# A post-norm decoder layer on one core: loads moved behind the first takes, another order of the stages, and normalisations applied by ScalarE

## The chip, the cores and the metric

The kernel runs on one core of a Trainium2 chip. The metric is the device time of one execution in microseconds (us). TensorE multiplies matrices, VectorE, ScalarE and GpSimd work on tiles, and SyncE only issues transfers (DMAs). In the rows PE is TensorE, PEld its weight loads, DVE is VectorE, ACT is ScalarE, POOL is GpSimd, SP is SyncE; a name with a q at its end (SPq, ACTq) is that engine's instruction queue.

## What is computed

Four batches of 256 rows of 128 numbers pass through self-attention, cross-attention and a small network, each followed by a residual sum and a layer normalisation without gain:

```python
x = layernorm(x + attn(x))          # latent attention, 16 heads of 8, causal
x = layernorm(x + xattn(x, ctx))    # keys: 512 context rows, then the 256 own rows (causal)
x = layernorm(x + ffn(x))           # 64 inputs, each through its own 1 -> 16 -> 1 net
def layernorm(x): return (x - mean(x)) / sqrt(var(x) + 1e-5)
```

## The kernel before

**Units and steps.** Eight units are worked on: unit u below 4 is the self-attention of batch u (kind 1), unit 4 + b the cross-attention of batch b (kind 2). Each unit has four groups of four heads, so there are 32 steps, 0 to 31. A step has three streams of work. S stages (`score`, L1022) make scores on TensorE only to find each row's maximum: four per step of kind 1, twelve per step of kind 2, eight of them over the context keys; VectorE reduces each from its bank (L869, L871), combines them (L876), and GpSimd splits the maximum into three bf16 parts (L709 to L715). A `shift` stage turns these into rows of negative maxima (PE L1097, ScalarE L801), and a `rows` stage sends them by two small DMAs (L599) into spare rows of the queries; steps of kind 1 send them from ScalarE's queue, steps of kind 2 from SyncE's. T stages (`score_pair`, L1036) then make the scores again, transposed and with the maximum already subtracted, ScalarE takes the exponential (L774), and `pv` stages (L1086) multiply by the values. Causal masks are added on TensorE from the tiles `neg` and `negT` (L1018) or applied by GpSimd afterwards (L724). `drain` copies the heads out (ScalarE L782), and `norm` (PE L1106, DVE L914, L917) divides by the sum.

**Split, put, take.** Queries and keys are used as three bf16 parts. A `qk` stage of a unit (PE L1129, L1130) or an `m` stage of a batch's context keys (L1135) makes them in f32; ScalarE takes the high part (L789), VectorE the rest (L886), and GpSimd the mid and low parts (L607 to L609, L732 to L735); for unit 0 VectorE does these too. Then SyncE stores the parts to DRAM (`put`, L633 to L641), waits until they have landed, and reads them back in another layout (`take`, two DMAs: L655 for `qk`, L660 for `km`). The S stages of a unit start only when its take has landed. SyncE's queue runs in order: while it waits for a put to land, what is queued behind it waits too, the rows of kind 2 among it. The split buffers `spl` and `left` are a ring of `SPL` = 3.

**Normalisations.** There are twelve: `ln1`, `wo` and `mo` for each batch. VectorE adds the residual into the one tile `res` and makes mean and variance (L849, L852); GpSimd adds epsilon (L739) and raises to the power of -1/2 (L742); VectorE applies `(res - mean) * rstd` in two instructions of 128 x 128 (L905). Behind `ln1` comes `x1T`, the transposed input of unit 4 + b; behind `wo` come `x2T`, `s`, `hid`, `g` and `mo` (the network, called MLP in the planner). The next normalisation waits until the last was applied (`res_free`, L841).

**The order.** `schedule()` (L157) is a planner that runs before the kernel is built. It simulates the engines with the costs in `COST`, `PE_COST`, `ACT_COST` and so on, takes at each point the stage that can start soonest (ties by ranks such as `p_late`, `p_mlp`), and so writes one list of stages; each engine goes through that list in order, and semaphores join them. `LATE` names stages that need nothing of the attention (splits, values) with the first step whose S stages must have been reached before they may be placed: in the kernel before `qk` 3 from step 6, `m` 0 from step 2, `m` 3 from step 20. `s_ahead` and `t_ahead` say how far S and T may run ahead of VectorE and ScalarE. In the order that it gives, the eight units' takes are spread over the first half of the kernel.

**The start.** Weights are folded on TensorE (L953) behind matmuls on a zero tile (`keep_warm`, L958), the folded weights are copied out by ScalarE and VectorE, VectorE then blanks key rows (L591) and makes the bf16 identity tiles (L836, L838). SyncE loads the weights, and behind the put of the first split it issues the loads of `ctxT` (1 MB), `x` (512 KB) and the biases (L643 to L645). `m` 0 waits for `ctxT`, `ln1` 0 for `x`, the first biased copy of a normalised row (L749) for the biases.

## Time and profile before

| | us |
|---|---|
| median of the runs (293.07 and 293.66) | 293.37 |
| the profiled execution | 289.13 |
| its span, from the first to the last instruction | 287.3 |
| TensorE busy | 242.1 (84%) |
| VectorE busy | 194.5 (68%) |
| ScalarE busy | 159.9 (56%) |
| GpSimd busy | 99.8 (35%) |

The durations and waits below come from the one profiled execution. A busy share is a mean over stages with different limits, and a busy TensorE need not be at its peak, as the ends of its matmuls are modelled. The windows view gives busy time by stretch and the clock that TensorE was granted there, 1.00 for 2.4 GHz and 0.50 for 1.2 GHz. The chain of waits follows back from the last instruction what released each step. The timeline lists instructions in order of time, runs of equal ones merged.

### The profile page before, as it was taken

To read this page: it belongs to the slowest core of one execution; us is meant where nothing else is said; L and a number is where in the kernel's file an instruction comes from. 1 tells how busy PE (TensorE), PEld (TensorE's weight loads), DVE (VectorE), ACT (ScalarE), POOL (GpSimd) and SP (SyncE) were. 2 spreads that over 40 slices of the span, in tenths; PEclk is the share of its full clock that TensorE was granted. 3 is DMA by queue.
4 is the path that set the end of the run, shared out by engine and by line. 5 is a ranking of instruction groups with operands and counts; after the bars stand their busy time and mean duration, and the time that the engine had idled before them with its cause. 6 is when DMAs were issued, how large, how long until landed. Compare 5 with 4: busy or idle time off the path is not lost.

```text
span 287.3 us, 13772 instructions
## 1 busy us (share of the span) xinstructions
PE 242.1 (84%) x5973; PEld 144.6 (50%) x5973; DVE 194.5 (68%) x429; ACT 159.9 (56%) x367; POOL 99.8 (35%) x250
## 2 busy tenths in 40 slices
PE   8920487699957999999998699999999999999882
PEld 6710345367534647574554265545654465545651
DVE  1830397676234596979999358999889997842652
ACT  1400026355524277668786328888678858879230
POOL 8750075435331252334463002422224212531131
PEclk9985599789965799999999579999999999999998
DMA  4169996000896036454569300000000000000000
GB/s 149 56 186 325 252 224 136 9 7 33 267 230 131 14 116 113 120 107 121 107 212 182 57 3 3 5 7 7 3 5 3 5 4 5 2 5 22 22 18 18
DMA packets 22716, 23.66 MB, mean 82 GB/s; under 512 B 1472, under 2 KB 20224, under 8 KB 22528
## 3 DMA queue, kind: packets, MB, share of 16 engines
q1 hardware_dynamic: 22224, 22.55, 31.2%
q8 instruction: 47, 0.77, 1.2%
q10 hardware_dynamic: 432, 0.23, 0.3%
q14 instruction: 13, 0.11, 0.1%
HBM read 12.62 MB, written 9.96 MB: 79 GB/s over the span
## 4 chain that ended last, share of the span: by engine, by line
PE 46%; DVE 23%; DMA 11%; SPq 7%; issue 6%; ACT 3%; POOL 2%; ACTq 1%; POOLq 0%; DVEq 0%
PE psum L1011 14%; PE psum L1086 11%; DVE pm L869 11%; DMA qk<-scr_qk 5%; DVE pm L871 5%; PE psum L1106 5%; DMA qk<-shift_rows 4%; PE psum L1018 3%; PE psum L958 3%; DMA scr_m<-spl 2%; PE psum L1135 2%; PE psum L1173 1%; ACT probs L774 1%; ACTq L599 1%; PE psum L1165 1%
## 5 line engine op out<-in xcount | busy, mean ns | idle before, releaser
L774 ACT ACTIVATE probs<-psum 128x512 f32<-128x512 f32 (+1 forms) x256 | 120.6, 553 | 38.6 <-PE psum L1011 20.4
L1011 PE MATMUL psum<-qk 51*32 51x128 bf16 (+3 forms) x2048 | 64.0, 270 | 27.1 <-DMA qk<-scr_qk 19.8
L871 DVE TENSOR_REDUCE pm<-psum 128x3 f32<-128x384 f32 x128 | 63.6, 550 | 32.4 <-PE psum L1018 32.1
L869 DVE TENSOR_REDUCE pm<-psum 128x1 f32<-128x512 f32 x128 | 79.1, 681 | 6.5 <-PE psum L1011 6.5
L1086 PE MATMUL psum<-probs,v 128*9 128x256 f32 (+1 forms) x1024 | 66.3, 371 | 2.4 <-issue 1.8
L1011 PEld LDWEIGHTS psum<-qk 48*32 48x32 bf16 (+1 forms) x2048 | 35.7, 97 | 52.2 <-DMA qk<-scr_qk 20.3
L1011 PE MATMUL psum<-qk,km 51*32 51x256 bf16 x1024 | 37.9, 278 | 2.8 <-DMA qk<-shift_rows 2.4
L724 POOL TENSOR_SCALAR_AFFINE_SELECT probs<-probs 128x512 f32<-128x512 f32 x32 | 20.3, 640 | 56.8 <-ACT probs L774 56.6
L1011 PE MATMUL psum<-km,qk 48*32 48x512 bf16 x512 | 35.7, 393 | 0.2
L1086 PEld LDWEIGHTS psum<-probs,v 128*9 128x9 f32 x1024 | 22.9, 91 | 24.8 <-issue 12.6
L1018 PE MATMUL psum<-neg,unit_b 64*32 64x256 bf16 x512 | 31.8, 312 | 0.0
L709 POOL CAST max_s<-maxima 128x8 bf16<-128x8 f32 x32 | 6.1, 191 | 62.3 <-DVE maxima L876 62.3
L789 ACT ACTIVATE spl<-psum 128x512 bf16<-128x512 f32 x12 | 7.2, 597 | 33.6 <-PE psum L1135 26.7
L1011 PEld LDWEIGHTS psum<-qk,km 51*32 51x32 bf16 x1024 | 15.3, 92 | 18.7 <-issue 5.4
L801 ACT ACTIVATE shift_rows<-psum 12x256 bf16<-12x256 f32 x32 | 11.5, 367 | 17.2 <-PE psum L1097 17.0
L1018 PE MATMUL psum<-negT,unit_b 64*32 64x256 bf16 x256 | 16.3, 301 | 0.0
L1106 PEld LDWEIGHTS psum<-wa_sb,headsT 128*128 128x128 f32 x128 | 15.3, 195 | 2.1 <-DVE pm L871 1.2
L958 PE MATMUL psum<-warm 128*128 128x256 bf16 x97 | 15.0, 303 | 1.2 <-DVE warm L826 1.2
L1011 PEld LDWEIGHTS psum<-km,qk 48*32 48x32 bf16 x512 | 12.1, 92 | 7.4 <-DVE pm L869 2.2
L1106 PE MATMUL psum<-wa_sb,headsT 128*128 128x36 f32 x128 | 15.7, 280 | 0.1
L1018 PEld LDWEIGHTS psum<-neg,unit_b 64*32 64x32 bf16 x512 | 14.2, 104 | 0.0
L782 ACT ACTIVATE headsT<-psum 128x256 f32<-128x256 f32 x32 | 12.0, 374 | 3.3 <-issue 2.3
(98 smaller groups left out, 264.1 us busy)
## 6 DMA issues: line engine op xcount, KB each, us to landing
qk<-scr_qk SPq DMA_DIRECT2D x16, 384.0 KB, 6.5
scr_qk<-spl SPq DMA_DIRECT2D x8, 384.0 KB, 2.6
scr_qk<-spl SPq DMA_DIRECT2D x24, 128.0 KB, 3.6
km<-scr_m SPq DMA_DIRECT2D x8, 384.0 KB, 6.3
scr_m<-spl SPq DMA_DIRECT2D x4, 384.0 KB, 3.0
ctxT_sb<-ctxT SPq DMA_DIRECT2D x1, 1024.0 KB, 6.2
scr_m<-spl SPq DMA_DIRECT2D x4, 256.0 KB, 3.0
wb_sb<-wb SPq DMA_DIRECT2D x1, 642.0 KB, 5.6
```

The costliest lines, as they stand in the source:

```text
L724: nc.gpsimd.affine_select(out=tile, in_=tile, compare_op=ALU.is_ge, fill=0.0, base=0, pattern=[[0, 2], [0, 2], [1, P]], channel_multiplier ...
L774: nc.scalar.activation(probs[:, ring % PRING, r, 0:cols], bank_of(s)[:, 0:cols], ACT.Exp, scale=SCALE).then_inc(exp_done, 1)
L782: nc.scalar.activation(headsT[:, t % (2 * NG), :], heads[:, 0:T], ACT.Copy).then_inc(drained, 1)
L789: nc.scalar.activation(parts_of(s)[0], m, ACT.Copy).then_inc(split_high, 1)
L801: last = nc.scalar.activation(shift_rows[:, t % ROWBUFS, :], m[0:PARTS * HG, 0:T], ACT.Copy, scale=-1.0)
L869: nc.vector.tensor_reduce(pm[:, place, 1 + 4 * qt:2 + 4 * qt], m, axis=AX.X, op=ALU.max).then_inc(reduced, 1)
L871: nc.vector.tensor_reduce(pm[:, place, 2:5], own_blocks(m), axis=AX.X, op=ALU.max).then_inc(reduced, 1)
L958: nc.tensor.matmul(m[:, 0:T], warm[:, 0:P], warm[:, 0:T], start=True, stop=True)
L1011: last = nc.tensor.matmul(o[STRIP * c:STRIP * (c + 1)], lhs[:, STRIP * c:STRIP * (c + 1)], rhs, start=start, stop=stop, skip_group_check=True)
L1018: last = nc.tensor.matmul(o[STRIP * c:STRIP * (c + 1)], half(unit_b, r, HALF), half(rows, r, HALF)[:, c, :, :], start=False, stop=True, sk ...
L1086: last = nc.tensor.matmul(heads[STRIP * j:STRIP * j + HS + 1, q0:T], v, weights, start=(k == 0), stop=(k == len(key_tiles(t)) - 1))
L1106: last = nc.tensor.matmul(m[:, n * cols:(n + 1) * cols], headsT[:, at, qt * P:(qt + 1) * P], used_rows, start=True, stop=True)
```

## The change

`ctxT` is loaded behind the take of the second split, `x` and the biases behind the take of the third. The bf16 identity tiles are made by ScalarE between its copies of folded weights. `apply` moves from VectorE to ScalarE as an activation with a scale and an offset per row; GpSimd makes the offset, with two more small instructions for each normalisation. The blanking of the first `km` moves behind the maxima of step 0. `neg` and `negT` are stored once and read twice; half of the first zero-tile matmuls go; the split ring has six places. The planner gets other costs, ranks and `LATE` steps, so the order of all stages changes; the network's stages lose most of their penalty (`p_mlp`), and a batch's `mo` may not precede a waiting `wo` 3.

```diff
-SPL = 3
+SPL = 6
-BLANK_AFTER = (2, 4, 6)
+BLANK_AFTER = (0, 2, 4, 6)
-LATE = [(("qk", 0), 0), (("qk", 1), 0), (("v1", 0), 0), (("qk", 2), 0), (("v1", 1), 0),
-        (("m", 0), 2), (("vm", 0), 4), (("qk", 3), 6), (("m", 1), 8), (("vm", 1), 10), (("m", 2), 16), (("vm", 2), 17),
-        (("m", 3), 20), (("vm", 3), 21)]
+LATE = [(("qk", 0), 0), (("qk", 1), 0), (("v1", 0), 1), (("qk", 2), 2), (("v1", 1), 4), (("m", 0), 4), (("vm", 0), 5),
+        (("qk", 3), 9), (("m", 1), 9), (("vm", 1), 10), (("m", 2), 17), (("vm", 2), 20), (("m", 3), 26),
+        (("vm", 3), 23)]
-COST = {"start": 9000, "s_ahead": 3000, "t_ahead": 1300, ... "gap": 350, ... "pv_hold": 400,
-        "p_misc": 0.0, "p_late": 1.0, "p_mlp": 4.0, "p_behind": 0.5, "p_pv": 2.5, "p_pv_on": 1.0, "p_row": 0.5, "p_switch": 0.3}
+COST = {"start": 7500, "s_ahead": 2200, "t_ahead": 1700, ... "gap": 500, ... "pv_hold": 200,
+        "p_misc": 0.0, "p_late": 1.0, "p_mlp": 0.5, "p_behind": 2.0, "p_pv": 2.2, "p_pv_on": 2.5, "p_row": 0.0, "p_switch": 2}
...
-SP_COST = {"put_qk": 1800, "put_m": 1400, ... "put_lands": 2300, "take_lands": 2300, "rows": 900,
+SP_COST = {"put_qk": 1800, "put_m": 1300, ... "put_lands": 3000, "take_lands": 3500, "rows": 900,
@@ schedule
+        if what == "mo" and n < B - 1 and ("wo", B - 1) in chain:
+            return NEVER
-            done[s] = run("dve", r, DVE_COST["apply"]) + 60
+            done[s] = run("act", r + 60, ACT_COST["apply"]) + 60
@@ SyncE
-                    if i == 0:
-                        sp.dma_start(ctxT_sb[:, :], ctxT).then_inc(ctxT_in, 16)
-                        sp.dma_start(x_sb...).then_inc(x_in, 16)
-                        sp.dma_start(bias_sb...).then_inc(bias_in, 16)
...
+                        if i == 1:
+                            sp.dma_start(ctxT_sb[:, :], ctxT).then_inc(ctxT_in, 16)
+                        elif i == 2:
+                            sp.dma_start(x_sb...).then_inc(x_in, 16)
+                            sp.dma_start(bias_sb...).then_inc(bias_in, 16)
@@ GpSimd
-            ones_under_memory(0)
...
+                    nc.gpsimd.tensor_scalar_mul(minus_mean[:, :], moments[:, :, 0], -1.0).then_inc(pool_step, 1)
+                    steps += 2
+                    pool.wait_ge(pool_step, steps)
+                    nc.gpsimd.tensor_tensor(rstd[:, :], vpe[:, :], minus_half[:, :], ALU.pow).then_inc(pool_step, 1)
                     steps += 1
                     pool.wait_ge(pool_step, steps)
+                    nc.gpsimd.tensor_tensor(offset[:, :], minus_mean[:, :], rstd[:, :], ALU.mult).then_inc(rstd_ready, 1)
@@ ScalarE
             fold_out(1, w1[:, 0, :])
+            act.wait_ge(wa_in, 16)
+            act.wait_ge(unit_ready, 1)
+            nc.scalar.activation(ident_b[:, :], ident, ACT.Copy).then_inc(ident_ready, 1)
+            for r in range(2):
+                nc.scalar.activation(half(unit_b, r, STRIP), ..., ACT.Copy).then_inc(ident_ready, 1)
             fold_out(4, w1[:, 1, :])
...
+                elif what == "apply":
+                    act.wait_ge(rstd_ready, ln_no[s[1:]] + 1)
+                    for i in range(QT):
+                        last = nc.scalar.activation(x1[:, b, i, :], res[:, i, :], ACT.Identity, bias=offset[:, i:i + 1],
+                                                    scale=rstd[:, i:i + 1])
@@ VectorE
-            dve.wait_ge(wa_in, 16)
-            nc.vector.tensor_copy(ident_b[:, :], ident).then_inc(ident_ready, 1)
-            for r in range(2):
-                nc.vector.tensor_copy(half(unit_b, r, STRIP), ...).then_inc(ident_ready, 1)
...
-                elif what == "apply":
-                    dve.wait_ge(rstd_ready, ln_no[s[1:]] + 1)
-                    for i in range(QT):
-                        last = nc.vector.tensor_scalar(x1[:, b, i, :], res[:, i, :], moments[:, i, 0:1], rstd[:, i:i + 1],
-                                                       ALU.subtract, ALU.mult)
@@ TensorE
-                    keep_warm(2, bank(n)[:, half_bank * T:(half_bank + 1) * T])
+                    keep_warm(1, bank(n)[:, half_bank * T:(half_bank + 1) * T])
```

## Rows read from the trace of the kernel before

**Rows 1.** Windows: per engine busy us and instructions, TensorE's granted clock, DMA, GB/s.

```profile
...
16.30:32.50 16.20, 0.00 (x0) 0.00 (x0) 0.72 (x2) 0.00 (x0) 3.75 (x6) 0.59 0.98 278
78.50:82.20 3.70, 0.37 (x5) 0.09 (x2) 0.18 (x1) 1.54 (x5) 1.90 (x3) 0.77 1.11 196
82.20:97.00 14.80, 12.59 (x341) 7.41 (x341) 8.38 (x19) 4.95 (x12) 2.35 (x12) 0.50 0.62 139
155.20:162.30 7.10, 3.35 (x84) 1.18 (x64) 2.73 (x7) 2.36 (x5) 1.54 (x6) 0.77 0.76 134
162.30:170.00 7.70, 7.69 (x140) 3.86 (x140) 5.30 (x9) 4.09 (x9) 0.64 (x1) 0.55 0.01 3
180.00:250.00 70.00, 68.92 (x2029) 37.18 (x2022) 64.48 (x132) 55.01 (x125) 22.01 (x60) 1.00 0.02 5
...
```

**Rows 2.** Timeline 8 to 14 us: start, duration, engine, operation, count, [idle before].

```profile
...
8.82 0.50 ACT L759 ACTIVATE w<-psum 128x128 f32<-128x128 f32 x2 [1.37 <-PE psum L953]
...
9.36 3.06 DVE L836 CAST ident_b<-wa_sb 128x128 bf16<-128x128 f32 x1
...
10.54 0.60 ACT L789 ACTIVATE spl<-psum 128x512 bf16<-128x512 f32 x1 [1.22 <-PE psum L1130]
...
13.87 0.69 DVE L886 TENSOR_TENSOR left<-psum,spl 128x512 f32<-128x512 f32 x1
...
```

**Rows 3.** Timeline 15 to 33 us: SyncE's DMA issues, first score matmuls.

```profile
...
15.85 0.33 SPq L633 DMA_DIRECT2D scr_qk<-spl  x1
...
17.94 0.50 SPq L643 DMA_DIRECT2D ctxT_sb<-ctxT  x1
...
19.61 0.74 SPq L633 DMA_DIRECT2D scr_qk<-spl  x1
...
23.47 1.74 SPq L655 DMA_DIRECT2D qk<-scr_qk  x2
...
32.59 0.55 PE L1011 MATMUL psum<-qk 48*32 48x128 bf16 x16 [16.39 <-DMA qk<-scr_qk]
...
```

**Rows 4.** DMA issues by line: count, KB each, median us to landing.

```profile
...
ctxT_sb<-ctxT SPq DMA_DIRECT2D x1, 1024.0 KB, 6.2
...
```

**Rows 5.** Tile qk: time from issue to landing of its large transfers.

```profile
...
DMA to landing us min/median/max: 4.6/6.5/9.8
```

**Rows 6.** Timeline of TensorE, 65 to 83 us.

```profile
...
65.36 0.70 PE L1129 MATMUL psum<-xT_sb,w 128*128 128x256 f32 x2
...
82.24 0.55 PE L1011 MATMUL psum<-qk 48*32 48x128 bf16 x16 [3.38 <-DMA qk<-scr_qk]
...
```

**Rows 7.** Chain of waits, 141 to 191 us: start, duration, what.

```profile
...
141.16 0.88 PE psum L1135 x2
...
148.95 4.62 DMA scr_m<-spl
...
155.24 7.03 DMA qk<-shift_rows
...
183.66 0.18 DVE maxima L876
...
190.58 0.18 DVE maxima L876
...
```

**Rows 8.** Groups by line and form: count, busy us, mean ns, idle before.

```profile
...
L905 DVE TENSOR_SCALAR x_sb<-res,moments,rstd 128x128 f32<-128x128 f32 x24 | 7.7, 361 | 6.5 <-POOL rstd L742 6.5
L591 POOL MEMSET km<- 128x2048 f32 x4 | 7.2, 1808 | 0.0
...
L711 POOL TENSOR_TENSOR max_left<-maxima,max_s 128x8 f32<-128x8 f32 x32 | 6.5, 203 | 2.6
...
L805 ACT ACTIVATE xT_sb<-psum,wb_sb 128x256 f32<-128x256 f32 x5 | 2.4, 474 | 6.9 <-PE psum L1173 3.6 <-PE psum L1159 3.3
L809 ACT ACTIVATE xT_sb<-psum 128x256 f32<-128x256 f32 x6 | 2.3, 384 | 5.6 <-PE psum L1120 5.6
...
```

**Rows 9.** Timeline of the tail.

```profile
...
269.09 1.30 PE L1165 MATMUL psum<-xT_sb,wb_sb 17*128 17x256 f32 x16
...
```

More of the change, by code:

```diff
@@ L72 @@
 LATE_STEP = dict(LATE)
-COST = {"start": 9000, "s_ahead": 3000, "t_ahead": 1300, "slack": 60, "lat": 200, "switch": 110, "load": 90,
-        "window": 0, "borrow": 400, "gap": 350, "fill": 115, "filled": 0.6, "pv_soon": 300, "pv_few": 1, "pv_left": 3, "pv_hold": 400,
-        "p_misc": 0.0, "p_late": 1.0, "p_mlp": 4.0, "p_behind": 0.5, "p_pv": 2.5, "p_pv_on": 1.0, "p_row": 0.5, "p_switch": 0.3}
+COST = {"start": 7500, "s_ahead": 2200, "t_ahead": 1700, "slack": 60, "lat": 200, "switch": 110, "load": 90,
+        "window": 0, "borrow": 400, "gap": 500, "fill": 115, "filled": 0.6, "pv_soon": 300, "pv_few": 1,
+        "pv_left": 3, "pv_hold": 200, "p_misc": 0.0, "p_late": 1.0, "p_mlp": 0.5, "p_behind": 2.0, "p_pv": 2.2,
+        "p_pv_on": 2.5, "p_row": 0.0, "p_switch": 2}
@@ L77 @@
 PE_COST = {"pv": 430, "pv_half": 225, "shift": 120, "norm": 1050, "x1T": 220, "yT": 220, "x2T": 220, "qk": 880,
            "m": 880, "v1": 900, "vm": 900, "v2": 450, "wo": 450, "s": 430, "hid": 440, "g": 900, "mo": 450}
-ACT_COST = {"T512": 525, "T256": 290, "shift": 370, "drain": 390, "x1T": 330, "yT": 330, "x2T": 330, "qk": 530, "m": 530,
-            "v1": 540, "vm": 540, "v2": 340, "s": 400, "g": 400, "hid": 530, "rows": 900}
-DVE_COST = {"S512": 610, "S384": 480, "comb": 200, "norm": 700, "x1T": 400, "yT": 400, "x2T": 400, "qk": 660, "m": 660,
-            "v1": 650, "vm": 650, "v2": 410, "s": 420, "g": 420, "hid": 610, "ln1": 1300, "wo": 1300, "mo": 1300, "apply": 700,
+ACT_COST = {"T512": 477, "T256": 265, "shift": 264, "drain": 264, "x1T": 264, "yT": 264, "x2T": 264, "qk": 480, "m": 480,
+            "v1": 480, "vm": 480, "v2": 264, "s": 430, "g": 430, "hid": 480, "rows": 900, "apply": 530}
@@ L83 @@
+DVE_COST = {"S512": 598, "S384": 465, "comb": 95, "norm": 850, "x1T": 340, "yT": 340, "x2T": 340, "qk": 600, "m": 600,
+            "v1": 600, "vm": 600, "v2": 340, "s": 400, "g": 400, "hid": 600, "ln1": 1450, "wo": 1450, "mo": 1450,
             "low": 900}
-POOL_COST = {"hilo": 1100, "causal": 680, "rstd": 1250, "after": 950, "low": 1700}
-SP_COST = {"put_qk": 1800, "put_m": 1400, "take_qk": 900, "take_m": 900, "put_lands": 2300, "take_lands": 2300, "rows": 900,
+POOL_COST = {"hilo": 1100, "causal": 600, "rstd": 1320, "after": 870, "low": 1950}
@@ L86 @@
+SP_COST = {"put_qk": 1800, "put_m": 1300, "take_qk": 900, "take_m": 900, "put_lands": 3000, "take_lands": 3500, "rows": 900,
            "rows_land": 2200}
@@ L396, in schedule @@
         waiting = [s for s in chain if s[0] not in MISC and ready(s) < NEVER]
+        assert best or waiting, "the order of the stages has no way on"
         if best:
@@ L462, in decoder_layer @@
         rstd = sb("rstd", [P, QT])
+        minus_mean = sb("minus_mean", [P, QT])
+        offset = sb("offset", [P, QT])
         x1b = sb("x1b", [P, B, QT, C])
@@ L761, in _ @@
             fold_out(1, w1[:, 0, :])
+            act.wait_ge(wa_in, 16)
+            act.wait_ge(unit_ready, 1)
+            ident = wa_sb[:, WA["ident"]:WA["ident"] + P]
+            nc.scalar.activation(ident_b[:, :], ident, ACT.Copy).then_inc(ident_ready, 1)
+            for r in range(2):
+                nc.scalar.activation(half(unit_b, r, STRIP), half(ident, r, STRIP)[:, HALF * r:HALF * r + STRIP],
+                                     ACT.Copy).then_inc(ident_ready, 1)
             fold_out(4, w1[:, 1, :])
@@ L789, in _ @@
                     nc.scalar.activation(parts_of(s)[0], m, ACT.Copy).then_inc(split_high, 1)
+                elif what == "apply":
+                    kind_, b = s[1], s[2]
+                    act.wait_ge(rstd_ready, ln_no[s[1:]] + 1)
+                    for i in range(QT):
+                        last = nc.scalar.activation(x1[:, b, i, :], res[:, i, :], ACT.Identity, bias=offset[:, i:i + 1],
+                                                    scale=rstd[:, i:i + 1])
+                    last.then_inc({"ln1": x1_ready, "wo": x2_ready, "mo": x3_ready}[kind_], 1)
                 elif what == "rows" and rows_on_act(s[1]):
@@ L900, in _ @@
                     row_moments()
-                elif what == "apply":
-                    kind_, b = s[1], s[2]
-                    dve.wait_ge(rstd_ready, ln_no[s[1:]] + 1)
-                    for i in range(QT):
-                        last = nc.vector.tensor_scalar(x1[:, b, i, :], res[:, i, :], moments[:, i, 0:1], rstd[:, i:i + 1],
-                                                       ALU.subtract, ALU.mult)
-                    last.then_inc({"ln1": x1_ready, "wo": x2_ready, "mo": x3_ready}[kind_], 1)
                 elif s in dve_no:
@@ L1017, in mask @@
                 for c in range(HG):
-                    last = nc.tensor.matmul(o[STRIP * c:STRIP * (c + 1)], half(unit_b, r, HALF), half(rows, r, HALF)[:, c, :, :],
+                    last = nc.tensor.matmul(o[STRIP * c:STRIP * (c + 1)], half(unit_b, r, HALF), half(rows, r, HALF)[:, c, :].unsqueeze(1).to_broadcast([HALF, 2, P]),
                                             start=False, stop=True, skip_group_check=True)
```

22 lines of the change are left out of this document (9 added, 13 removed).

## The prediction

> **What bounds the kernel now.** I read the windows first, because a mean over the span hides three bad stretches [rows 1]. From 16.3 to 32.5 us TensorE does nothing. From 78.5 to 82.2 it is busy for 0.37 of 3.70 us, and in the 14.8 us behind that the granted clock is 0.50, the lower level (1.2 GHz), after an engine that had stood still. From 155.2 to 162.3 it is busy for 3.35 of 7.10 us, and the next 7.7 us are granted 0.55. From 180 to 250 nothing is left: TensorE 68.92 and VectorE 64.48 of 70 us at full clock. So what can be won lies in the waits of the first 170 us, each with its slow stretch behind it, and a little in VectorE's work later.
>
> Next I asked what ends each wait. The timeline of the start shows VectorE making the identity tiles for over 3 us, while the high part of the first split is there at 10.54 + 0.60 = 11.14 and VectorE's share of it starts at 13.87 [rows 2]. SyncE then issues the first put at 15.85, the three loads from 17.94 to 19.61, another put, and the first take only at 23.47; the first scores start at 32.59 [rows 3]. The second wait ends with the take of `qk` 3, whose matmuls ran at 65.36 and whose scores start at 82.24 [rows 6]. In the third, the chain of waits shows SyncE held for 4.62 us by a put of `m` 3 and then a row transfer of 3 KB that takes 7.03 us behind two takes [rows 7].
>
> **The change, part by part.** The sum is against the profiled execution, 289.13 us (span 287.3 and 1.8 around it); the median of the runs is 293.37, 1.47% more, and I scale by that at the end.
>
> **Identity tiles on ScalarE.** VectorE keeps both blankings of key rows and loses the casts, so its first subtraction can start at about 11.2 instead of 13.87: 2.7 us earlier. ScalarE's three copies fall in its idle 1.37 us before 8.82, one copy of that size being some 0.25 to 0.3 us [rows 2]; the cost taken is nothing, and 0.8 us if that gap closes. The halved zero matmuls end before the first weights arrive, also nothing.
>
> **Loads moved.** Three issues (17.94 to 19.61, 1.67 us) leave SyncE's queue ahead of the second put and the first take, and 1 MB + 0.5 MB + 0.13 MB leave the transfers ahead of it [rows 3, 4]; at 278 GB/s [rows 1] that is 6.0 us of traffic. The new start: first put at 13.2, its issues 2.1 us; the second split comes from GpSimd at about 16 and its put is issued by 18.2; the first put has landed by then or shortly after, the take is issued at 18.9 and its second half lands 0.9 + 6.5 later [rows 5], at 26.3. That is 6.3 us before 32.59, both edits together. Bounds: 2.7 (traffic was not the limit) and 8.2 (landing in 4.6). What is late next: the loads go behind the second and third takes, so `ctxT` lands near 35 us, wanted by `m` 0 from step 4, and `x` a little later, wanted by `ln1` 0, which needs all four steps of unit 0 first. I see no loss, at most 2 us on `m` 0, which has slack until step 16.
>
> **The new order.** Its effect can't be read from a row, so I bound it by the two waits that it can remove or repeat. The wait for `qk` 3 lasted 16.9 us from its matmuls [rows 6]. Without it 3.3 idle us go, and the 12.59 busy us at half clock become 6.3: 9.6 us in all [rows 1]. `qk` 3 is now barred until step 9 instead of 6, but it ran only at 65.36 anyway, after 33 us of scores; S may run less far ahead (2.2 instead of 3.0 us), which gives it openings sooner, and an earlier first step shifts everything. Bounds 0 and -9.6; I take half, -5. The wait on SyncE at 155 costs 3.75 idle us and 7.7 us at 0.55, worth 4.2 at full clock: 7.2 [rows 1]. The planner now counts on later landings, but `m` 3 moves from step 20 to 26, among rows. Bounds -7.2 (gone) and +7.2 (twice); I take -2. The blanking of one `km`, 1.81 us of GpSimd [rows 8], now stands behind the maxima of step 0 and ahead of those of step 1: +0.3, at most +1.8. The network's stages go earlier; those of `hid` 2 took 1.30 us of TensorE in the tail [rows 9], ahead of `wo` 3: -1, bounds -1.3 and +1.
>
> **Normalisations on ScalarE.** VectorE loses 24 x 361 ns = 8.7 us, and its 6.5 us of waiting for GpSimd [rows 8]. That counts only where VectorE sets the pace, as in the 70 us from 180 on, a quarter of the span: I take -2, a quarter of it, bounds 0 and -8.7. For each normalisation GpSimd does two more small instructions of 203 ns and one more handover, +0.5 us. ScalarE's price isn't in the trace, as no activation there has both a scale and an offset per row. An activation of 256 columns takes 474 ns with an offset per row and 384 without [rows 8], so one such operand is 90 ns; two copies of 128 columns take 0.50 us [rows 2], and the pair with four operands 0.50 + 0.36 = 0.86 us, against 0.72 on VectorE. So each normalisation gets about 0.7 us longer. In the middle that is covered by the scores of other steps, and behind the last `pv` `wo` 3 and `mo` 3 stand bare: +1.4. Bounds 0.7 and, if all twelve lay on the path, 8.4.
>
> The Trainium skill, "ScalarE: Activation LUTs", Rules for kernel authors, speaks against this: adds and multiplies belong on VectorE. Its section What ACT_TABLE_LOAD costs gives 186 ns + 0.833 ns per column, about 93 ns for each operand by pointer and 93 ns of overlap; by that a pair is 0.87 us, an estimate, the same +1.4. The 90 ns of the rows agree with its 93.
>
> The new waits: ScalarE waits for the offset, and exponentials, drains and shift copies queue behind it, on which `pv` and T wait; VectorE's next residual sum waits for ScalarE to free `res`. VectorE's waits of this kind came to 6.5 us in all [rows 8]. The planner places an `apply` when its model says that it is ready, so I add nothing; the bound is a rival below.
>
> **Sum:** -6.3 - 5 - 2 + 0.3 - 1 - 2 + 1.4 = -14.6, so 289.1 - 14.6 = 274.5, and times 1.0147 **278.5 us**.
>
> **The rivals.** *The start's gain is eaten.* The first units need three takes, and the loads now stand between them and the takes of units 2 and 3; if S of unit 2 waits for `qk` 2 (placed from step 2 now, from the start before), only the identity tiles' 2.7 remain, nothing of the order's gains, and +1.7 (0.3 + 1.4) against it: 288.1, scaled 292, no change. For it: the transfers were at 0.98 of their share from 16.3 to 32.5 [rows 1], and every byte must still move. Against: 6 us of it moves behind the first scores.
>
> *Slower: SyncE's queue.* Rows of kind 2 stand behind puts and takes. `m` 3, placed from step 26, needs about 20 us from its matmuls at 141.16 to the landing of `km`, while a step is 7 us (183.66 to 190.58) [rows 7], and unit 7 starts two steps later, at step 28; `m` 2 now falls among rows too. If three takes stop T as one did, two more at 7.2 are +14.4, unit 7 waits 20 - 14 = 6 more, against -6.3 - 2 - 1 + 1.7 = -7.6 elsewhere: +12.8, scaled 306; with one more instead of two, +5.6, 299. It decides from the second stopped take on. Against: with `qk` 5 to 7 and `m` 3 all taken among rows before, the chain shows one such stop, where two takes fell together.
>
> *ScalarE becomes the bound.* From 180 to 250 it is busy for 55.01 of 70 us [rows 1]. A quarter of the twelve normalisations adds 3 x 0.86 = 2.6 us; only with waits of 4 us each in its queue would its 15 free us be used up. Then those 12 us come back: -14.6 + 12 = -2.6, scaled 291. The Trainium skill's page named above would point here.
>
> *The order removes both waits whole:* -6.3 - 9.6 - 7.2 - 1 - 2 + 1.7 = -24.4, so 269 scaled.
>
> **How the numbers follow.** Forecast 0.64, whose own range is 270 to 288, reaching past 287.5 with 0.03; start eaten 0.14; SyncE's queue 0.12; ScalarE 0.04; both waits gone 0.06. About 2% (5.9 us) is what a measurement of this kernel can tell from no change, so faster ends at 287.5 and slower starts at 299.2. Faster: 0.61 + 0.06 = 0.67. Same: 0.03 + 0.14 + 0.04, and 0.02 of the milder end of SyncE's queue, 0.23. Slower: 0.10. The range runs from 265, which leaves out the far end of the last rival, to 294, which holds the first and third rivals; left out are SyncE's queue and some 0.06 at the lower edge.
>
> **What would show it.** The start: VectorE's first subtraction at 11 to 11.5, first scores at 25 to 27. `qk` 3: scores of step 12 without TensorE standing idle and at 1.00 behind it. SyncE: no row transfer of 5 us or more in the second half. Normalisations: pairs of 0.8 to 0.9 us on ScalarE, three GpSimd steps about 0.5 us longer, `wo` 3 and `mo` 3 in the closing chain. VectorE: some 186 us busy in place of 194.5. Wrong would be a first score after 30 us, a second idle stretch with the clock at 0.50 that is as long as the old one, or S of unit 7 waiting for `km`.

## The result: slower, where faster was forecast

The changed kernel takes 302.04 us in the median against 294.5 for the kernel before, measured beside it on the same chip: a ratio of 1.0212, 95% interval 1.0107 to 1.0317. The forecast was 278.5 with a range of 265 to 294. The profiled execution after takes 303.61 us (span 301.4). Executions of one kernel spread over some 3%, and the ratios leave the long ones out; the trace after is of a long one (the three that count took 295.96 to 300.03 us) and the trace before of a short one (289.13), so the 14 us between the two traces stand for some 6 by the ratio.

First the start, read as in [rows 2, 3]: the timeline of the changed kernel from 8 to 19 us (start, duration, engine, line, operation).

```profile
8.45 0.60 ACT L806 ACTIVATE spl<-psum 128x512 bf16<-128x512 f32 x1 [1.22 <-PE psum L1141]
...
9.08 0.69 DVE L904 TENSOR_TENSOR left<-psum,spl 128x512 f32<-128x512 f32 x1 [0.66 <-ACT spl L806]
...
11.05 0.33 SPq L639 DMA_DIRECT2D scr_qk<-spl  x1
...
15.75 2.32 SPq L657 DMA_DIRECT2D qk<-scr_qk  x4
18.11 0.47 SPq L659 DMA_DIRECT2D ctxT_sb<-ctxT  x1
```

VectorE's first subtraction comes 4.8 us earlier, the first put 4.8, the takes 7.7. All of that arrives at the scores and then is lost. TensorE's timeline after, of all its lines those with the waits that tell most:

```profile
22.82 0.55 PE L1022 MATMUL psum<-qk 48*32 48x128 bf16 x16 [11.37 <-DMA qk<-scr_qk]
...
47.57 0.39 PE L1022 MATMUL psum<-qk 48*32 48x128 bf16 x16 [2.52 <-DMA qk<-scr_qk]
...
52.94 0.61 PE L1022 MATMUL psum<-qk 51*32 51x256 bf16 x14 [3.86 <-issue]
...
79.31 0.39 PE L1022 MATMUL psum<-qk 48*32 48x128 bf16 x16 [1.44 <-DMA qk<-scr_qk]
...
129.59 1.07 PE L1022 MATMUL psum<-qk,km 51*32 51x256 bf16 x32 [6.54 <-DMA qk<-shift_rows]
...
218.44 1.04 PE L1022 MATMUL psum<-qk,km 51*32 51x256 bf16 x24 [2.49 <-DMA qk<-shift_rows]
...
285.09 0.41 PE L1131 MATMUL psum<-wa_sb,x_sb 128*128 128x128 f32 x2 [2.03 <-ACT x_sb L811]
```

The first scores start 9.8 us earlier than in [rows 3], and the kernel ends 14.1 us later. So in these two traces 23.9 us are lost behind the first scores, and some 16 by the ratio. The windows from the first scores to the end part them (length, TensorE busy, then the other engines, and in the third place from the end the granted clock), first before, then after:

```profile
32.59:287.30 254.71, 227.49 (x5881) 133.28 (x5881) 185.04 (x412) 154.88 (x358) 85.06 (x226) 0.92 0.29 69
```

```profile
22.82:301.40 278.58, 235.97 (x5895) 141.78 (x5895) 178.58 (x388) 164.42 (x386) 93.81 (x254) 0.90 0.30 70
...
123.80:129.60 5.80, 0.01 (x3) 0.01 (x4) 0.47 (x4) 0.00 (x0) 1.36 (x4) 0.79 1.11 194
129.60:140.00 10.40, 10.34 (x209) 5.54 (x213) 4.62 (x9) 6.82 (x16) 2.89 (x8) 0.50 0.28 44
...
276.00:301.40 25.40, 15.45 (x105) 10.47 (x105) 5.23 (x19) 5.70 (x13) 4.90 (x14) 0.73 0.04 11
```

TensorE stands idle for 42.6 us instead of 27.2 (15.4 more), and for almost the same count of matmuls it is busy 8.5 us longer, at a lower mean clock. The worst place is the stretch from 123.80 to 140.00: TensorE does nothing for 5.8 us, and then runs 10.4 us at 0.50, the level of 1.2 GHz. From the last drain to the end, 25.4 us at 0.73 stand against 22.1 at 0.96 before.

Where the lead goes can be told by the starts of the instruction that combines a step's maxima, before and after: step 0 35.4 and 25.7 (9.7 ahead), step 11 65.8 and 62.2, step 16 109.9 and 108.8, step 18 134.2 and 136.1, step 19 141.7 and 148.2, last drain 265.2 and 276.0 (10.8 behind). 6 us go between steps 0 and 11, 2.5 by step 16 and 7.7 by step 19. At step 25 the two are level again (197.6 and 197.4), since the kernel before has its own stop in between; then 8.4 us more go by step 31 (249.9 and 258.0), and 6 from there to the end. The windows of these six steps, before and after:

```profile
197.61:249.87 52.26, 51.30 (x1453) 28.07 (x1453) 47.06 (x98) 39.93 (x91) 15.77 (x44) 1.00 0.02 4
```

```profile
197.41:258.04 60.63, 56.74 (x1442) 31.36 (x1440) 47.48 (x99) 44.56 (x103) 19.74 (x54) 0.94 0.13 32
```

TensorE is idle there for 3.9 us instead of 1.0, and busy 5.4 us longer for as many matmuls: the network's stages `s`, `hid`, `g` and `mo` (L1170, L1176, L1184, L1189) take 6.5 us of it, 1.5 before, and `m` 3 takes 1.0. From the maxima of step 31 to the end the kernel before takes 37.4 us and the changed one 43.4. Two runs below with the same order part this: e_order, with the normalisations on VectorE, takes 38.1, so the work done ahead isn't saved here, and e_rows, with them on ScalarE, takes 41.6 at a granted clock of 0.91 where the changed kernel had 0.80. So 1.8 us of the 6 go with this execution's clock, and most of the rest with the normalisations.

The chain of waits after names the wait of step 8 and the stop at 123.80 (start, duration, what):

```profile
33.56 1.74 POOL km L597
...
38.08 0.33 SPq L645
...
39.49 0.68 SPq L657
...
40.21 7.32 DMA qk<-scr_qk
...
47.57 0.39 PE psum L1022 x16
...
111.46 0.91 SPq L605
...
113.22 0.36 SPq L657
...
115.12 7.01 DMA scr_m<-spl
...
122.15 0.33 SPq L667
...
123.03 0.72 SPq L605
...
123.80 5.75 DMA qk<-shift_rows
```

Line 645 issues a put of `m`, 657 a `qk` take, 667 a `km` take, 605 rows. The split of unit 2, now barred until step 2, makes SyncE's put of `m` 0 and then the take of unit 2 so late that step 8 waits for it; the blanking of `km` stands in the same chain. In the second stretch SyncE issues a take of `qk` 5, puts `m` 2 and waits for that put's 7.01 us ahead of its take; the rows of step 17 are queued behind, and then need 5.75 us for 3 KB. That is the stop of [rows 7] again, 30 us earlier: the rows land sooner than the 7.03 us of then, but TensorE is idle for 5.8 us where it was for 3.75. In the changed kernel it comes a second time at 212.77, with `m` 3 and the rows of step 26.

The normalisations, by form:

```profile
L811 ACT ACTIVATE x_sb<-res,offset,rstd 128x128 f32<-128x128 f32 x24 | 10.8, 511 | 10.0 <-POOL offset L752 10.0
```

A pair takes 0.87 to 0.88 us in the tail, on ScalarE, and up to 0.96 ahead of it. VectorE is busy for 184.3 us in place of 194.5.

### The profile page after: what moved, and what is told of

It reads as the page before. It is cut to its first block, busy times and chain, and to the rows that moved or that the text cites. A ratio compares the mean times of both kernels' runs of the same rounds, so it can differ in the third digit from the quotient of the medians.

```text
span 301.4 us, 13755 instructions
## 1 busy us (share of the span) xinstructions
PE 245.8 (82%) x5953; PEld 148.8 (49%) x5953; DVE 184.3 (61%) x401; ACT 168.2 (56%) x395; POOL 102.3 (34%) x274
## 4 chain that ended last, share of the span: by engine, by line
PE 51%; DMA 14%; DVE 9%; issue 6%; ACT 6%; POOL 6%; SPq 4%; ACTq 2%; POOLq 0%; DVEq 0%
PE psum L1022 18%; PE psum L1097 15%; DMA qk<-scr_qk 7%; DMA qk<-shift_rows 4%; PE psum L1117 4%; DVE pm L887 3%; PE psum L1029 3%; ACT probs L791 2%; DMA scr_m<-spl 2%; PE psum L1184 2%; DVE pm L889 2%; PE psum L969 2%; ACTq L605 1%; DVE left L904 1%; PE psum L1156 1%
## 5 line engine op out<-in xcount | busy, mean ns | idle before, releaser
L1022 PE MATMUL psum<-qk 51*32 51x128 bf16 (+3 forms) x2048 | 61.1, 264 | 21.2 <-DMA qk<-scr_qk 15.3
L1022 PEld LDWEIGHTS psum<-qk 51*32 51x32 bf16 (+1 forms) x2048 | 36.4, 96 | 43.9 <-DMA qk<-scr_qk 16.1
L1022 PE MATMUL psum<-qk,km 51*32 51x256 bf16 x1024 | 37.1, 285 | 10.4 <-DMA qk<-shift_rows 9.0
L1097 PEld LDWEIGHTS psum<-probs,v 128*9 128x9 f32 x1024 | 24.9, 94 | 27.1 <-issue 13.5
L1029 PE MATMUL psum<-neg,unit_b 64*32 64x256 bf16 x512 | 29.4, 304 | 0.4 <-issue 0.4
L1022 PEld LDWEIGHTS psum<-qk,km 51*32 51x32 bf16 x1024 | 16.7, 94 | 25.4 <-DMA qk<-shift_rows 10.1
L825 ACT ACTIVATE shift_rows<-psum 12x256 bf16<-12x256 f32 x32 | 11.5, 365 | 14.8 <-PE psum L1108 7.4
L1029 PE MATMUL psum<-negT,unit_b 64*32 64x256 bf16 x256 | 15.1, 288 | 3.4 <-issue 3.4
L833 ACT ACTIVATE v<-psum 128x512 f32<-128x512 f32 (+1 forms) x10 | 5.2, 517 | 22.1 <-PE psum L1156 22.1
L1022 PEld LDWEIGHTS psum<-km,qk 48*32 48x32 bf16 x512 | 11.3, 91 | 10.5 <-ACT probs L791 3.2
L811 ACT ACTIVATE x_sb<-res,offset,rstd 128x128 f32<-128x128 f32 x24 | 10.8, 511 | 10.0 <-POOL offset L752 10.0
L1029 PEld LDWEIGHTS psum<-neg,unit_b 64*32 64x32 bf16 x512 | 14.1, 102 | 0.7 <-issue 0.7
```

Of the source, the lines that this page charges most:

```text
L811: last = nc.scalar.activation(x1[:, b, i, :], res[:, i, :], ACT.Identity, bias=offset[:, i:i + 1], scale=rstd[:, i:i + 1])
L825: last = nc.scalar.activation(shift_rows[:, t % ROWBUFS, :], m[0:PARTS * HG, 0:T], ACT.Copy, scale=-1.0)
L1022: last = nc.tensor.matmul(o[STRIP * c:STRIP * (c + 1)], lhs[:, STRIP * c:STRIP * (c + 1)], rhs, start=start, stop=stop, skip_group_check=True)
L1029: last = nc.tensor.matmul(o[STRIP * c:STRIP * (c + 1)], half(unit_b, r, HALF), half(rows, r, HALF)[:, c, :].unsqueeze(1).to_broadcast([HAL ...
L1097: last = nc.tensor.matmul(heads[STRIP * j:STRIP * j + HS + 1, q0:T], v, weights, start=(k == 0), stop=(k == len(key_tiles(t)) - 1))
```

## The experiments

Two theories stood against each other first: that the order carries the loss (rivals: the loads, the normalisations on ScalarE), and, within the order, late splits against SyncE's queue against the network's tail. All ratios are to the kernel before, run beside the kernel in question.

**The parts one by one.** *e_apply*: the kernel before, with the normalisations alone moved.

```
-  last = nc.vector.tensor_scalar(x1[:, b, i, :], res[:, i, :], moments[:, i, 0:1], rstd[:, i:i + 1], SUB, MULT)
+  last = nc.scalar.activation(x1[:, b, i, :], res[:, i, :], ACT.Identity, bias=offset[:, i:i + 1], scale=rstd[:, i:i + 1])
```

> The kernel before, same order of stages, with the twelve normalisations applied by ScalarE and the offset made by GpSimd. Theory O (the new order loses the time: late splits, and rows held in SyncE's queue): 0 to +2 us, ratio 1.00 to 1.007, all of it in the tail. Theory N (the normalisations on ScalarE lose it): about +6 us, ratio 1.02, with exponentials held up behind waits for the offset.

Measured: 0.9864 (0.9763 to 0.9965). The move helps by itself, which neither theory expected. By form it takes 489 ns each, with half the waiting that the changed kernel has:

```profile
L800 ACT ACTIVATE x_sb<-res,offset,rstd 128x128 f32<-128x128 f32 x24 | 10.5, 489 | 4.6 <-POOL offset L748 4.5
```

Its trace places the gain. It is 2.1 us ahead of the kernel before at step 12 and 6.1 at step 16: TensorE's wait for `qk` 3 is down from 3.38 us [rows 6] to 0.56, and the 14.8 us from 80.40 on are granted 0.88 where they had 0.50 [rows 1].

```profile
80.45 0.39 PE L1017 MATMUL psum<-qk 48*32 48x128 bf16 x16 [0.56 <-DMA qk<-scr_qk]
```

From step 23 to step 31, where VectorE is fullest, nothing more is gained (4.8 us ahead, then 3.9).

*e_order*: the changed kernel with three of its parts undone: identity tiles and normalisations on VectorE, and the loads behind the first put. The order stays, and with it the small edits (six split buffers, the blanking, the masks, the halved zero matmuls).

```
-  ACT.Copy of ident_b, unit_b; ACT.Identity of x1; loads behind takes 1 and 2
+  VectorE's copies and tensor_scalar as before; loads behind the put of split 0
```

> The changed kernel's order, with the start (identity tiles on VectorE, loads behind the first put) and the normalisations on VectorE as before. Theory O: 3 to 5% slower than before, as the order's waits stay and the earlier start is gone; both row transfers of steps 17 and 26 land 5 us or more after issue. Theory N: no change, ratio 1.00.

Measured: 1.0377 (1.0295 to 1.0459). The order with little else is worse than the whole change. Its rows of step 17 stop TensorE for 5.15 us, and its last drain is at 282.9.

*e_oldorder*: the changed kernel with the planner's lists of before, except that `m` 0 and `vm` 0 had to stay at steps 4 and 5.

```
-  LATE, COST, ..., SP_COST as after
+  LATE, COST, ..., SP_COST as before, ("m", 0) at 4, ("vm", 0) at 5
```

> The changed kernel with the planner's costs, ranks and steps of before (only m 0 and vm 0 kept at steps 4 and 5, as ctxT is loaded later): new start, normalisations on ScalarE, old order. Theory O: faster than before by 1.5 to 3%, ratio 0.97 to 0.985, first scores near 23 us. Theory N: 0 to 2% slower, as what the normalisations cost stays.

Measured: 1.0122 (1.0048 to 1.0196). It can't be told from the change (the intervals overlap), and e_apply promised more: two entries in the list are enough to give another plan, and step 12 still waits 2.56 us for the take of unit 3.

*e_rows*: the changed kernel with the rows of steps 17 and 26 sent from ScalarE's queue.

```
-  rows_on_act(t): kind(t) == 1
+  rows_on_act(t): kind(t) == 1 or t in (17, 26)
```

> The changed kernel, same order; only the row transfers of steps 17 and 26 are issued from ScalarE's queue in place of SyncE's. Theory O: TensorE's waits for shift_rows at 124 and 213 us (6.5 and 2.5 us, each with a slow stretch behind) shrink to 1 us or less and the kernel takes 288 to 294 us, ratio 0.98 to 1.00. If the rows are late because the takes fill the DMA engines and not because the queue stands: the waits stay above 3 us together and the ratio stays at 1.01 to 1.03. Theory N: ratio stays at 1.02.

Measured: 1.0079 (1.0025 to 1.0134). The wait of 6.54 us becomes the first of these two in TensorE's timeline:

```profile
128.40 0.40 PE L1027 MATMUL psum<-qk,km 51*32 51x256 bf16 x11 [1.02 <-DMA qk<-shift_rows]
...
134.38 0.40 PE L1027 MATMUL psum<-qk,km 51*32 51x256 bf16 x4 [2.07 <-issue]
```

By the middles SyncE's queue is worth some 1.3% (1.0212 to 1.0079), but the two intervals just overlap, and the 0.98 to 1.00 that was expected did not come. It is at most a part of the loss.

**The start in the old order.** For an earlier start two theories stood: that it is kept to the end (S), or that the landing of `qk` 3 is a gate which eats it (G). *e_ident* is e_apply with the identity tiles on ScalarE; *e_early_old* puts the three loads right behind the weights as well, into the stretch in which the transfers wait for the first split; *e_loads_old* puts them where the change does.

```
   sp.dma_start(wb_sb[:, :], wb)
+  sp.dma_start(ctxT_sb[:, :], ctxT); sp.dma_start(x_sb, ...); sp.dma_start(bias_sb, ...)      # e_early_old
   ...
   sp.dma_start(dst, src[r]).then_inc(qk_in[n], 16)
+  if i == 1: ctxT;  elif i == 2: x, biases                                                    # e_loads_old
```

> The kernel before in its own order, with the normalisations on ScalarE and, now too, the identity tiles made by ScalarE; the loads stay behind the first put. First scores 2 to 3 us earlier than 31.9. Theory G (the start's gain ends at step 12, whose scores wait for the split of qk 3, placed behind step 11 in every order): step 12's scores start within 1 us of 82 and the ratio stays at 0.98 to 0.99. Theory S (an earlier start is kept to the end): ratio 0.97 to 0.98.

> As the last, and the loads of ctxT, x and biases issued right behind the weights, where the DMA engines stand idle. First scores at 22 to 25 us. Theory G: step 12 starts at 78 to 82 us and the ratio stays at 0.975 to 0.99. Theory S: ratio 0.955 to 0.97.

> The old order, unchanged, with the identity tiles and the normalisations on ScalarE and the three loads where the changed kernel has them: ctxT behind the take of qk 1, x and biases behind that of qk 2. First scores near 25 us. m 0 stands behind step 1 in this order and waits for ctxT: if that wait holds TensorE, 4 to 8 us go there and the ratio is 0.98 to 0.995; if it is hidden, ratio 0.965 to 0.975 as with the loads behind the weights.

Measured: 0.9847 (0.9778 to 0.9917), 0.9682 (0.9619 to 0.9746) and 1.0033 (0.9955 to 1.0111). The identity tiles add nothing that can be told from e_apply, though the first scores come 1.3 us earlier (30.58). The early loads bring them to 26.06 and about 1.7% of the time: in this order an earlier start is kept. The change's own place for the loads brings them to 25.45 and loses it all, and a line of TensorE's timeline says where, as `m` 0 stands in the queue ahead of the scores of step 2:

```profile
34.92 2.04 PE L1143 MATMUL psum<-ctxT_sb,wb_sb 128*128 128x512 f32 x2 [7.03 <-DMA ctxT_sb<-ctxT]
```

**The start in the new order.** *e_early_new* gives the changed kernel the early loads; it has the engines, the work and the start of e_early_old, and another order with the small edits named at e_order.

> The changed kernel in its own order, with the loads of ctxT, x and biases issued right behind the weights. If the moved loads delay the takes and the supply of instructions behind them (the 3.86 us at 49 us): that gap shrinks below 1.5 us and the kernel is 3 to 6 us faster than the changed one, ratio 1.00 to 1.01. If not: ratio stays at 1.015 to 1.025.

Measured: 1.023 (1.0147 to 1.0312), beside 0.9682 on the same chip: at an equal start the new order costs 16.3 us in the medians (300.38 and 284.06). First scores 25.99 and 26.06; maxima of step 8 at 52.6 and 49.9, of step 11 at 64.0 and 57.7, last drains 284.3 and 260.9 (the two traces are of executions of 309.85 and 288.87 us). The gap put down to issue (3.86 us in the changed kernel) stays, 3.22 us at 54.73. The first scores come 3.2 us later than in the changed kernel, and 2.9 us of that stand ahead of the first high part (11.31 and 8.45): two of the first split's matmuls take 1.06 us here and 0.59 there, at a granted clock of 1.00 in both.

**Inside the order.** *e_new_qk2* sets the split of unit 2 back to the start by hand, with everything else in its place; *e_new_qk2_rows* also sends the rows of 17 and 26 from ScalarE's queue.

```
   plan, bank_of_stage, before_in_bank, on_act, _ = schedule()
+  plan = sooner(plan, ..., ("qk", 2), ahead of the first S, put ahead of S0, take ahead of S1)
```

> The changed kernel's order with the three loads right behind the weights, and the split of qk 2 placed by hand ahead of step 0, its put ahead of step 0's scores, its take ahead of step 1. If the late split of qk 2 is the first thing that the new order loses: no wait for a take ahead of step 8 (2.06 us, and 3.22 without a releaser behind it, in the kernel without this edit), step 11's maxima done 4 to 6 us sooner than 63.99, and 3 to 6 us faster in all, ratio 1.00 to 1.012. If the loss sits later alone: step 11 sooner, the time within 1.5 us, ratio 1.015 to 1.025.

> As the first, and the rows of steps 17 and 26 from ScalarE's queue. If SyncE's queue is a loss of its own beside the late split: another 3 to 5 us, ratio 0.985 to 1.00. If the two overlap: within 1.5 us of the first. In either case it stays above the old order's 0.968, as the other waits of the new order (step 15, the tail) are not touched.

Measured: 297.63 us beside 293.18, without an interval, and 1.0015 (0.9919 to 1.0111). The wait of step 8 for a take goes (what is left there is 2.27 us put down to issue), step 11 comes at 57.9 instead of 64.0; of these 6 us, 2.9 were there from the first scores (23.11 instead of 25.99). Both repairs together give back about 2% of the 5.5.

*e_qk3*: e_early_old with the split of unit 3 ahead of step 9, its put ahead of step 10 and its take ahead of step 11; it asks whether the wait of [rows 6] is the gate of the old order.

```
+  plan = sooner(plan, ..., ("qk", 3), ahead of S9, put ahead of S(10, 2), take ahead of S11)
```

> The second of these, with the split of qk 3 placed ahead of step 9 by hand, its put ahead of the last scores of step 10 and its take ahead of step 11; everything else in the old order. Theory G: step 12's scores no longer wait for the take, start before 72 us, and the kernel is 5 to 9 us faster than the second of these, ratio 0.95 to 0.965. Theory S: within 2 us of the second.

Measured: 0.9657 (0.9584 to 0.973), no different from e_early_old. The wait for the take is gone from TensorE's timeline, and the maxima of step 12 are still combined late, at 81.33 (77.43 in e_early_old):

```profile
81.33 0.18 DVE L913 TENSOR_REDUCE maxima<-pm 128x8 f32<-128x24 f32 x1
```

So that wait was not the gate, and G falls: in this plan the second pass of scores and `pv` of earlier steps stand ahead of step 12 in TensorE's queue. The wait in e_early_old was only 0.73 us, so the run does not price the 3.38 us of before.

*e_early_rows*: e_early_old with the rows of step 20, the ones of the stop of [rows 7], from ScalarE's queue.

> The old order with the identity tiles and the normalisations on ScalarE and the loads right behind the weights (ratio 0.968 before this edit), and the rows of step 20, which stood behind the put of m 3, from ScalarE's queue. If that stop costs what its idle time and the slow clock behind it came to (7.2 us at most): 3 to 6 us faster, ratio 0.950 to 0.960, the gap before T of step 20 under 1.5 us. If the rows are late because of the takes' traffic: within 1.5 us, ratio 0.965 to 0.972.

Measured: 0.9696 (0.9608 to 0.9784). TensorE's wait for these rows shrinks from 1.41 to 0.73 us; the time is the same within the interval.

**LATE or costs.** What was left, some 3%, was parted between the planner's two inputs, all with the early loads and the changed kernel's engines.

```
f_late_old:          LATE of before (m 0 at 4, vm 0 at 5),  costs and weights of after
f_cost_old:          LATE of after,   costs and weights of before
f_weights_old:       LATE of after,   engines' durations of after, first line of COST (weights) of before
f_late_weights_old:  LATE of before, weights of before, durations of after
```

> The new order with the loads right behind the weights, but with the earliest steps of the splits of before (m 0 at step 4, vm 0 at step 5), the planner's costs and weights staying new. Two ends are known: new steps with new costs 1.023 of before, the old order with the same start and engines 0.968. If the late splits carry the loss: 0.97 to 0.98, no wait for the take of unit 2 at step 8, maxima of step 11 near 58 us. If the costs and weights carry it: 1.01 to 1.03. If only the old steps and the old costs together give a good order: over 1.0 here and in the two runs below.

> The same, the other way about: the new earliest steps of the splits, and all costs, engines' durations and weights of the planner as before (it also plans the normalisations on VectorE; they still run on ScalarE). If the late splits carry the loss: 1.01 to 1.03, with a wait for the take of unit 2. If the costs carry it: 0.97 to 0.98, the rows of steps 17 and 26 still behind puts of m 2 and m 3. If only the pair of before is good: over 1.0.

> New earliest steps, new durations of each engine's work, but the line of weights and lookaheads (start, s_ahead, t_ahead, gap, pv_hold and the p_ weights) as before. If the weights carry the loss: 0.97 to 0.99. If the steps or the durations do: 1.01 to 1.03. Beside the run before it this parts weights from durations.

> Earliest steps and weights as before, only the durations (and ScalarE as the normalisations' engine) new in the planner. If the durations are harmless: as the old order with this start, 0.965 to 0.98. If they carry the loss, by another order of the same splits: over 1.0.

Measured, medians beside 297.31 for the kernel before (289.94 to 299.78 in these rounds), without intervals: 311.32 (1.047), 306.71 (1.032), 296.31 (0.997) and 301.63 (1.015). Neither input carries the loss alone. f_late_old has no late split and is the slowest kernel of all, though with 20.1 us of gaps put down to issue (below); f_weights_old has the late list and is the fastest of the four. Only the old lists, whole, gave an order at 0.97, and they ran without the small edits of the change; no run has both. The rival that said so (only the pair is good) stands, and the theory that the late splits alone explain the loss falls.

**The gaps that no wait explains.** TensorE's timelines hold gaps of 1 to 5 us, mostly in the middle of one group of scores, put down to issue. The largest, in f_late_old:

```profile
38.23 0.40 PE L1027 MATMUL psum<-neg,unit_b 64*32 64x256 bf16 x3 [4.84 <-issue]
```

They stand in or behind stretches of busy transfers. To see whether such traffic makes them, *g_takes* reads unit 7's parts again, into a tile that nothing reads, behind the rows of steps 22, 24, 26, 28 and 30 of e_early_rows, and *g_loads* reads `ctxT` again there.

```
   send_rows(sp, s[1])
+  if s[1] in (22, 24, 26, 28, 30): sp.dma_start(spare, scr_qk of unit 7)      # g_loads: sp.dma_start(spare, ctxT)
```

> The best order found (early loads, old order, rows of step 20 from ScalarE's queue; 0.9696 of before), with five takes of unit 7 read a second time, into a tile that nothing reads, behind the rows of steps 22, 24, 26, 28 and 30. In that kernel the stretch from 165 to 250 us has its TensorE busy for 81.57 of 85 us, DMA at 0.02, and no gap above 0.24 us that is put down to issue. If such gaps come from the takes' traffic itself: several gaps of 1 to 4 us put down to issue appear behind the extra takes, and the time rises by 5 to 20 us, to 0.985 to 1.04. If they come from the order of the early steps and only stand beside the takes by chance: no gap above 0.5 us, and 0.965 to 0.975.

> The same with a second read of ctxT (1 MB in 128 long rows) in the place of each extra take, to tell short packets from long ones. If any traffic makes the gaps: as with the takes, longer where the transfer is longer. If the takes' many short packets make them: few gaps or none, 0.965 to 0.98. If neither matters: as the kernel without them, 0.97.

Measured: 0.9739 (0.9577 to 0.9902) and 0.9554 (0.9386 to 0.9723); neither can be told from e_early_rows. Window 165 to 250 us, e_early_rows first, then g_takes (the last two columns are DMA share and GB/s):

```profile
165.00:250.00 85.00, 81.57 (x2345) 43.27 (x2344) 69.77 (x144) 69.53 (x158) 27.52 (x79) 1.00 0.02 6
```

```profile
165.00:250.00 85.00, 78.94 (x2222) 41.60 (x2210) 67.68 (x138) 65.05 (x148) 26.79 (x76) 0.98 0.28 50
```

And g_takes' timeline, TensorE's gaps and the first extra take:

```profile
171.49 0.29 PE L1033 MATMUL psum<-qk,km 51*32 51x256 bf16 x4 [2.55 <-issue]
...
184.21 0.93 SPq L644 DMA_DIRECT2D spare<-scr_qk  x2
...
241.77 0.69 PE L1187 MATMUL psum<-xT_sb,wb_sb 17*128 17x256 f32 x2 [0.67 <-issue]
```

The one long gap comes ahead of the first extra take, and behind them issue makes 0.67 us at most, so takes are not enough for one. Up to step 22 the three kernels have the same order, and yet e_early_rows has gaps of 0.84 and 2.30 us at 41.5 and 47.1, g_takes of 1.53 and 2.30 there, and g_loads neither. What makes them stays open. They are not the loss between the traces before and after: before has 7.2 us of them above 0.7 us behind the first scores, after 7.7. Between the other kernels they differ: 5.4 us in f_weights_old, 7.0 in e_early_old, 10.7 in e_early_new, 11.3 in f_cost_old, 14.8 in f_late_weights_old and 20.1 in f_late_old. So a part of what these runs lay to the lists is gaps of unknown cause. One stands ahead of step 15 in e_early_new:

```profile
96.01 3.60 PE L1115 MATMUL psum<-wa_sb,headsT 128*128 128x36 f32 x16 [3.44 <-issue]
```

The 7.15 us behind it are granted 0.50. e_order and e_rows have it too, with 2.5 us; e_early_old and the changed kernel have none there.

## Why the prediction was wrong

**The step that failed is the new order.** It was given -5, -2 and -1 us, and it is worth +3.8% by itself (e_order), some 11 us, and 16 at the early start (in both with the small edits, which no run parts from it). "Its effect can't be read from a row, so I bound it by the two waits that it can remove or repeat" was the error: the bounds took the old plan's two waits for the whole of what an order can do. A new plan makes new waits (step 8 for unit 2, rows of 17 and of 26), one of them with 10.4 us at the lower clock behind it, and interleaves 32 steps differently; its upper bound had to lie far above zero.

The terms inside it: the wait for `qk` 3 was 3.38 us and is 1.44, and the 13.7 us from 83.30 on are granted 0.88 instead of 0.50, much as hoped; but steps 11 to 16 take 46.6 us instead of 44.1, with 1058 matmuls between them instead of 924, so nothing of the -5 arrives. The stop on SyncE was forecast at -2 with +7.2 at the far end; the far end came, two stops. The network earlier was given -1, with +1 at most. In e_order the stretch behind the last drain is 21.6 us instead of 22.1, so the tail saves 0.5; but 5.0 us more of the network stand between steps 25 and 31, where TensorE had 1.0 us left, and 8.4 us go there. That the network makes it is read from the rows; no run moves it alone.

**The start** was forecast at -6.3 and came to -9.8, beyond its bound of -8.2, and partly for another reason. e_order leaves the identity tiles on VectorE, and yet its first subtraction starts at 9.50, 0.4 us behind the changed kernel and 4.4 ahead of the kernel before. The casts that held VectorE for over 3 us [rows 2] are short there:

```profile
7.69 0.30 DVE L841 CAST ident_b<-wa_sb 128x128 bf16<-128x128 f32 x1
7.77 0.45 DVE L843 CAST unit_b<-wa_sb 32x32 bf16<-32x32 f32 x2
```

In the kernel before GpSimd fills tiles beside them until 12.34, and the longest of these fills is the `km` that the change moves away:

```profile
9.64 1.82 POOL L591 MEMSET km<- 128x2048 f32 x1
```

In e_order the fills end at 7.92, as the masks are halved and that fill is gone. So the 2.7 us came, but by luck: two small edits, of which the sum has only +0.3 for the blanking, had freed VectorE already, and moving the casts adds 0.4 us at most in this order. In the order of before, with the fills in place, it brings the first scores 1.3 us earlier (e_ident). That the fills stretch the casts is read from these rows; no run changes the fills alone.

Besides that the first high part came at 8.45 instead of 10.54, as the zero matmuls, whose halving was costed at nothing, end at 4.41 instead of 6.50. That isn't a sure gain: with the early loads the high part comes at 11.31 with half of them and at 11.43 with all. No run tried this edit alone. That the gain is carried to the end was assumed without a reason; in the old order with early loads it is, in the new one it isn't.

**The loads** were said to cost nothing, at most 2 us on `m` 0. In the old order they cost 7.03 us just there (e_loads_old), since `m` 0's slack until step 16 doesn't count: its matmuls stand in TensorE's queue ahead of the scores of step 2. In the new order `m` 0 comes later, and moving the loads early changes nothing in the time (1.0212 and 1.023), though the first scores come 3.2 us later, mostly from the slower matmuls told at e_early_new.

**The normalisations** were sized too small: +1.4 for their length and -2 for VectorE make -0.6, and e_apply measures -1.4% (-0.35 to -2.4), about 4 us. That VectorE's relief makes it isn't shown: the trace of e_apply gains at the wait for `qk` 3, and nothing from step 23 on, in the 70 us for which the -2 was given. The end costs more than the +1.4: from the maxima of step 31 on e_apply takes 40.6 us instead of 37.4, at the same granted clock of 0.97 and with the same 470 matmuls. The length was right: pairs of 0.86 were forecast and are 0.87 to 0.88 in the tail. Here the Trainium skill, "ScalarE: Activation LUTs", Rules for kernel authors, would keep such adds and multiplies on VectorE; one instruction is shorter there in this case too (361 ns, 489 on ScalarE), but the kernel is faster with them on ScalarE, and the measurement decides. The estimate of 0.87 us from the Trainium skill, "ScalarE: Activation LUTs", What ACT_TABLE_LOAD costs (its figures give 0.86), agrees with the pairs.

**The rivals.** "The start's gain is eaten" (0.14) named the wait for unit 2 that came, and took it for the end of the matter. "SyncE's queue" (0.12) named the mechanism, the tiles and nearly the time: two more stops at 306, or one at 299. That the time is near is luck, as repairing the two stops gives back only 1.3% by the middles of the intervals. Both came true together with a third part that no rival named, the rest of the order. The rows place some of it, the network's stages between steps 25 and 31; its cause as a whole stays open, and the four mixed plans say that it isn't in one list. That ScalarE becomes the bound (0.04) falls with e_apply.

**A version that beats both.** e_early_old, e_qk3 and e_early_rows (0.9682, 0.9657, 0.9696, not to be told apart) keep the order of before, take over the normalisations and the identity tiles, and issue the loads right behind the weights.

## What to carry to other kernels

Where a planner writes the order, a change to its lists is a new program: lay its plan beside the old one and follow the takes, puts and rows in each queue, step by step, and let the range reach as far as earlier plans differ, here from 0.97 to 1.05 with the same engines and early loads. An earlier first instruction is worth what the next queued wait lets through: look which load stands first in the engine's queue, not which is due first. Small transfers that scores wait for can stop TensorE when they stand in a queue behind a put and its take; sending them from another queue shortened the wait (6.54 to 1.02 us), and gained 1.3% by the middles of two overlapping intervals in the new order, and nothing measurable in the order of before. When an engine's instruction is far longer than its like elsewhere, look what the other engines do beside it before moving it.

## What the runs showed of the hardware

3 KB of rows needed 5.6 to 5.8 us when they were issued behind takes, and 7.03 before [rows 7]. Kernels with the same order up to step 22 differ in gaps of up to 2.3 us that no semaphore explains, as told above. A cast of 128 x 128 on VectorE took 3.06 us beside GpSimd's fills and 0.30 in e_order, where they ended at 7.92; in e_apply the first cast took 0.27, and the two small ones behind it, beside the `km` fill, 2.91. And the zero matmuls at the start are no fixed time: 28 of them took from 4.53 us (e_apply) to 6.15 us (e_early_old), as the two lines of TensorE's first stretch show, e_apply first, then e_early_old.

```profile
1.24 4.53 PE L964 MATMUL psum<-warm 128*128 128x256 bf16 x28 [1.24 <-DVE warm L839]
```

```profile
1.24 6.15 PE L964 MATMUL psum<-warm 128*128 128x256 bf16 x28 [1.24 <-DVE warm L845]
```
